# Half a group at a time: the first feed-forward layer of the first group in two halves of 256 rows

## The edit

The first group's first layer becomes 16 chunks of 256 columns (8 chunks for the first 256 rows, then 8 for the others), with banks used four deep (gate and up share one bank). It starts when the expert loop is over and the first half is there. The second half's sums, statistics, turns, product with W1 and norm leave the loop and stand between the first half's chunks on TensorE, VectorE and ScalarE. The first half's block numbers move too, `add_row_half(0)` goes from GpSimd to VectorE, the gathers of the second half of `y_first` move to blocks 44 to 46, and the weight panels' loads are let go at earlier conditions.

```diff
 NREST = NBLK - E
 JW = DK * P + H
-Y_AT = (31, 31, 32, 32, 33, 34, 35, 36)
-ROOT2_AT, ROW_AT, ROOT3_AT = (40, 46), (41, 46), (46, 46)
-ADD_AT, STAT_AT = (25, 28, 31, 36), (26, 29, 33, 37)
-TURN3_AT, HIGH3_AT, LOW3_AT, PART_AT, X3_AT = (30, 37), (31, 38), (32, 39), (33, 40), (34, 41)
-NORM_AT, TURN4_AT, HIGH4_AT, LOW4_AT = (43, 45), (44, 47), (45, 48), (46, 48)
+Y_AT = (30, 30, 31, 32, 44, 45, 46, 46)
+ROOT2_AT, ROOT3_AT = (40, 46), (45, 46)
+ADD_AT = (28, 31)
+TURN3_AT, HIGH3_AT, LOW3_AT, PART_AT, X3_AT = 33, 33, 34, 35, 37
+NORM_AT, TURN4_AT, HIGH4_AT, LOW4_AT = 42, 43, 44, 45
 PAN_DVE = tuple(range(16, 24))
-RESIDUAL_AT = (12, 13, 14, 15, 27, 30, 38, 40, 44, 47)
+RESIDUAL_AT = (12, 13, 14, 15, 26, 29, 36, 37, 42, 43, 44, 45)
+PAN_L1 = (2, 4, 5, 9, 11, 13, 15)
 NXG, NXG_OLD = 10, 6
 DOWN = 4
 NCHK = 11
...
         f_pe, f_act, f_h, f_hh, f_hl = ([sem(f"{k}{s}") for s in range(FK)] for k in
                                         ("f_pe", "f_act", "f_h", "f_hh", "f_hl"))
+        h_pe, h_act, h_up, h_high, h_low = pe_xT, act_p, dve_pn, act_xT, dve_s
+        H_PE, H_ACT, H_UP, H_HIGH, H_LOW = DK * NG, TG * NG, NG, DK * NG, NG
         f_w3, f_w3r = [sem("f_w3a"), sem("f_w3b")], sem("f_w3r")
         f_out, f_dma, f_even = sem("f_out"), sem("f_dma"), sem("f_even")
...
         def half_turned():
             return bank_first[:, :].rearrange("p (k n) -> p k n", k=DK)
+
+        def part_of(n):
+
+            q, m = n // FK, n % FK
+            return q, m, halves(q)[1]
+
+        def part_scratch(n):
+            return sg[:, (n // 2 + 1) % 3, (n % 2) * 2 * P:(n % 2 + 1) * 2 * P]
+
+        def pair_scratch(p):
+            return sg[:, (p + 1) % 3, :].rearrange("p (m n) -> p m n", m=2)
+
+        def first_up_done(eng, n):
+            eng.wait_ge(h_up if n < FK else f_h[n - FK], H_UP + n + 1 if n < FK else 1)
+
+        def first_low_done(eng, n):
+            eng.wait_ge(h_low if n < FK else f_hl[n - FK], H_LOW + n // 2 + 1 if n < FK else 2)
         def tiles(g):
             return lambda j: X[:, (g % NG) * TG + j, :]
...
                     load_raw(eng, panel_at.index(i))
-            eng.wait_ge(n_T4, 2)
-            for b in range(4):
-                eng.wait_ge(dma_ys[b], 16 * len(range(b, NBLK, 4)))
-
-            eng.wait_ge(b_y, NBLK)
+            eng.wait_ge(b_tx, NBLK)
             for n in range(NRAW, NPAN):
+                if n == 16:
+
+                    eng.wait_ge(n_x2, TG)
+                if n == 20:
+
+                    eng.wait_ge(n_T4, 2)
+                if n == FIRST_PAN + 4:
+
+                    for b in range(4):
+                        eng.wait_ge(dma_ys[b], 16 * len(range(b, NBLK, 4)))
+                    eng.wait_ge(b_y, NBLK)
                 if n == FIRST_PAN:
                     eng.wait_ge(f_pe[FK - 1], 1)
...
                 for q in range(2):
                     if i == ROOT2_AT[q]:
                         root_half(2, q)
-                    if i == ROW_AT[q]:
-                        add_row_half(q)
+                        if q == 1:
+                            add_row_half(q)
                     if i == ROOT3_AT[q]:
                         root_half(3, q)
...
             for b in range(4):
                 eng.wait_ge(dma_ys[b], 16 * len(range(b, NBLK, 4)))
             for g in range(NG - 1):
-                eng.wait_ge(n_T4, counted(g))
                 if g == 0:
+                    eng.wait_ge(b_tx, NBLK)
                     for j in range(TG):
-                        eng.wait_ge(f_h[2 * j], 1)
+                        first_up_done(eng, 5 + 2 * j)
                         gather_rows(1, range(TOPK * j, TOPK * j + TOPK))
                 else:
+                    eng.wait_ge(n_T4, counted(g))
                     gather_rows(g + 1, range(TOPK * TG))
                 root(2, g + 1)
                 add_row(g + 1)
...
                 eng.tensor_tensor(xTl_first[:, :, cs], half_turned(), xTh_first[:, :, cs].bitcast(F32),
                                   ALU.subtract).then_inc(low_done, 1)
+            def add_row_half(q):
+                ts, _ = halves(q)
+                eng.wait_ge(n_T, q + 1)
+                eng.wait_ge(act_setup, ACT_LATE + 2)
+                eng.tensor_tensor(X[:, ts, :], X[:, ts, :], crow[:, 0:1, :].to_broadcast([P, 2, D]), ALU.add).then_inc(n_row, 1)
+
             def x3_half(q):
                 eng.wait_ge(n_row, q + 1)
                 eng.wait_ge(ln_rstd[2], q + 1)
...
                 if i in RESIDUAL_AT:
                     residual(RESIDUAL_AT.index(i))
-                for q in range(2):
-                    for j in (2 * q, 2 * q + 1):
-                        if i == ADD_AT[j]:
-                            row_added(0, j)
-                        if i == STAT_AT[j]:
-                            row_statistics(0, j)
-                            if j % 2:
-                                variance_half(2, q)
-                    if i == LOW3_AT[q]:
-                        low_half(q, n_h3, n_l3)
-                    if i == X3_AT[q]:
-                        x3_half(q)
-                    if i == X3_AT[q] + 1:
-                        statistics3_half(q)
-                    if i == NORM_AT[q]:
-                        normalise4_half(q)
-                    if i == LOW4_AT[q]:
-                        low_half(q, n_h4, n_l4)
+                if i in ADD_AT:
+                    row_added(0, ADD_AT.index(i))
+                    row_statistics(0, ADD_AT.index(i))
+                if i == ADD_AT[1]:
+                    variance_half(2, 0)
+                if i == LOW3_AT:
+                    low_half(0, n_h3, n_l3)
+                    add_row_half(0)
+                if i == X3_AT:
+                    x3_half(0)
+                    statistics3_half(0)
+                if i == NORM_AT:
+                    normalise4_half(0)
+                if i == LOW4_AT:
+                    low_half(0, n_h4, n_l4)
+
+            def first_layer_up(n):
+
+                q, m, cs = part_of(n)
+                eng.wait_ge(*((h_act, H_ACT + n + 1) if q == 0 else (f_act[m], 2)))
+                eng.scalar_tensor_tensor(part_scratch(n), bank[n % 4][:, 2 * P:4 * P], colv[:, C_S2 + m:C_S2 + m + 1],
+                                         part_scratch(n), ALU.mult, ALU.mult).then_inc(h_up if q == 0 else f_h[m], 1)
+
+            def first_half_low(p):
+
+                _, cs = halves(0)
+                eng.wait_ge(h_high, H_HIGH + p + 1)
+                eng.tensor_tensor(hA[1][:, 2 * p:2 * p + 2, cs], pair_scratch(p), hA[0][:, 2 * p:2 * p + 2, cs].bitcast(F32),
+                                  ALU.subtract).then_inc(h_low, 1)
+
+            def second_half_low(m):
+
+                _, cs = halves(1)
+                eng.wait_ge(f_hh[m], 1)
+                eng.tensor_tensor(hA[1][:, m, cs], part_scratch(FK + m), hA[0][:, m, cs].bitcast(F32),
+                                  ALU.subtract).then_inc(f_hl[m], 1)
+
+            for j in range(2, TG):
+                row_added(0, j)
+            for j in range(2, TG):
+                row_statistics(0, j)
+            variance_half(2, 1)
+            first_layer_up(0)
+            first_layer_up(1)
+            low_half(1, n_h3, n_l3)
+            first_layer_up(2)
+            x3_half(1)
+            statistics3_half(1)
+            first_layer_up(3)
+            normalise4_half(1)
+            first_layer_up(4)
+            first_layer_up(5)
+            low_half(1, n_h4, n_l4)
+            first_half_low(0)
+            first_layer_up(6)
+            first_layer_up(7)
+            first_half_low(1)
+            first_half_low(2)
+            for m in range(FK):
+                first_layer_up(FK + m)
+                if m == 0:
+                    first_half_low(3)
+                else:
+                    second_half_low(m - 1)
+            second_half_low(FK - 1)
+            for t in range(len(RESIDUAL_AT), NT):
+                residual(t)
             own.done()
             def x2(g):
...
                         eng.wait_ge(f_hh[m - 1], g + 1)
                         eng.tensor_tensor(hA[1][:, m - 1, :], sg[:, (m - 1) % 3, :], hA[0][:, m - 1, :].bitcast(F32),
                                           ALU.subtract).then_inc(f_hl[m - 1], 1)
-                    if g == 0 and len(RESIDUAL_AT) + m < NT:
-                        residual(len(RESIDUAL_AT) + m)
                 if g == 0:
                     own.done()
                 for layer, h in ((1, hB), (2, hA)):
...
                         silu(i)
                 if i >= DOWN:
                     rows_out(i - DOWN)
-                for q in range(2):
-                    if i == HIGH3_AT[q]:
-                        high_half(q, n_T, n_h3)
-                    if i == HIGH4_AT[q]:
-                        high_half(q, n_T4, n_h4)
+                if i == HIGH3_AT:
+                    high_half(0, n_T, n_h3)
+                if i == HIGH4_AT:
+                    high_half(0, n_T4, n_h4)
```

(100 more changed lines are left out.)

## The program it belongs to

```python
x = x + tanh(g_xattn[0]) * L0_xattn(layernorm(x), ctx, ctx, Wq, bq, Wk, bk, Wv, bv)   # attention over 64 keys
x = x + tanh(g_ffn[0])   * L0_ffn(layernorm(x), gate_w, w1, w3, w2)                   # 16 experts, top 2, + identity
x = x + tanh(g_xattn[1]) * L1_xattn(layernorm(x), ctx, W, b)                          # x @ W1.T + mean part + b
x = x + tanh(g_ffn[1])   * L1_ffn(layernorm(x), ...)                                  # below

def L1_ffn(x):                                   # x: 2048 rows of 256, hidden size 1024
    h = silu((x @ w1.T) * s1) * ((x @ w2.T) * s2)
    h = gelu((h @ h1.T) * sh1)
    h = gelu((h @ h2.T) * sh2)
    return (h @ w3.T) * s3
```

## The kernel as it stood

| | |
|---|---|
| median of 3 runs | 499.99 us |
| profiled execution, own time / span | 495.56 us / 493.1 us |
| TensorE (PE) busy | 473.1 us, 96% |
| VectorE (DVE) busy | 314.3 us, 64% |
| ScalarE (ACT) busy | 217.5 us, 44% |
| GpSimd (POOL) busy | 148.1 us, 30% |
| first layer: gate on ScalarE (L1572), up on VectorE (L1295), 128x512 | 688 ns, 751 ns |
| 128x512: high part on ScalarE (L1541), low part on VectorE (L1165) | 0.59 us, 0.68 us |
| chain that ended last: PE / DMA / POOL / DVE | 78% / 4% / 3% / 2% |

### One profiled run, no edit

One profiled execution on the slowest core, in us unless ns is written; L12 is line 12 of the kernel. 1 busy time (PEld: TensorE's weight loads), 2 busy tenths in 40 slices (PEclk: granted clock), 3 DMA queues, 4 the chain that ended last, 5 costly groups with the idle time before them and its releaser, 6 DMA issues.

```text
span 493.1 us, 7864 instructions
## 1 busy us (share of the span) xinstructions
PE 473.1 (96%) x2754; PEld 407.6 (83%) x2754; DVE 314.3 (64%) x850; ACT 217.5 (44%) x444; POOL 148.1 (30%) x154
## 2 busy tenths in 40 slices
PE   8979989989898999999999999999999999999996
PEld 7868879989796788888878888987888898888886
DVE  4988979958575775575468647356964735554523
ACT  4679937765575955313362212245121124512110
POOL 1877677777812412010531201062120101000000
PEclk9999999998999999999999999999999999999998
DMA  8977535997526684311311310041121002022001
GB/s 287 370 269 253 168 95 165 310 287 220 175 89 194 229 264 157 86 43 45 117 55 43 92 58 2 0 129 48 59 85 44 1 1 85 23 64 85 23 1 50
DMA packets 34481, 58.82 MB, mean 119 GB/s; under 512 B 4545, under 2 KB 18369, under 8 KB 34370
## 3 DMA queue, kind: packets, MB, share of 16 engines
q1 hardware_dynamic: 29776, 47.12, 29.3%
q0 software_dynamic: 3840, 10.49, 7.4%
q10 hardware_dynamic: 818, 0.61, 0.5%
HBM read 47.85 MB, written 14.42 MB: 126 GB/s over the span
## 4 chain that ended last, share of the span: by engine, by line
PE 78%; DMA 4%; POOL 3%; DVE 2%; ACT 1%; issue 1%; POOLq 0%
PE bank L2037 24%; PE bank L2038 24%; PE bank L2006 6%; PE bank L2009 6%; PE bank L2070 3%; PE bank L2069 3%; PE bank L1612 3%; PE bank L1614 3%; PE bank L1613 3%; POOL xg_new L661 1%; PE bank L1849 1%; DMA xg_new<-xb_dram,perm 1%; DMA y_first<-ys_dram,slots 1%; PE bank L1852 1%; DMA xg<-xb_dram,perm 1%
## 5 line engine op out<-in xcount | busy, mean ns | idle before, releaser
L1586 ACT ACTIVATE sg<-bank,colv 128x512 f32<-128x512 f32 x64 | 44.1, 690 | 175.5 <-PE bank L2038 175.5
L2037 PE MATMUL bank<-Ah,Wr 128*128 128x512 f32 x256 | 100.1, 391 | 0.0
L2037 PE MATMUL bank<-Bh,Wr 128*128 128x512 f32 x256 | 99.9, 390 | 0.0
L2038 PE MATMUL bank<-Al,Wr 128*128 128x512 f32 x256 | 99.7, 389 | 0.0
L2038 PE MATMUL bank<-Bl,Wr 128*128 128x512 f32 x256 | 99.7, 389 | 0.0
L2037 PEld LDWEIGHTS bank<-Ah,Wr 128*128 128x128 f32 x256 | 48.0, 188 | 11.1 <-DVE Al L1299 0.6
L2037 PEld LDWEIGHTS bank<-Bh,Wr 128*128 128x128 f32 x256 | 48.1, 188 | 9.8
L2038 PEld LDWEIGHTS bank<-Bl,Wr 128*128 128x128 f32 x256 | 48.1, 188 | 9.8
L2038 PEld LDWEIGHTS bank<-Al,Wr 128*128 128x128 f32 x256 | 48.1, 188 | 9.7
L1312 DVE CAST Ah<-sg 128x512 fp32r<-128x512 f32 x32 | 13.6, 424 | 59.7 <-ACT sg L1586 59.7
L1612 PE MATMUL bank<-EL,turned 128*128 (+1 forms) x133 | 41.9, 315 | 0.3 <-ACT yb L1518 0.3
(11 more groups left out here) (298 smaller groups left out, 1021.9 us busy)
## 6 DMA issues: line engine op xcount, KB each, us to landing
Wraw<-panels SPq DMA_DIRECT2D x44, 256.0 KB, 4.1
stage<-panels SPq DMA_DIRECT2D x44, 256.0 KB, 2.6
ES<-experts SPq DMA_DIRECT2D x16, 384.0 KB, 5.9
ys_dram<-yb SPq DMA_DIRECT2D x47, 128.0 KB
ys_dram<-x SPq DMA_DIRECT2D x1, 1920.0 KB, 8.0
X<-x SPq DMA_DIRECT2D x3, 512.0 KB, 7.1
xb_dram<-xb SPq DMA_DIRECT2D x3, 512.0 KB, 4.5
out<-outb SPq DMA_DIRECT2D x3, 512.0 KB, 3.3
```

What stands on the lines that cost most here:

```text
L1586: eng.activation(sg[:, (8 * layer + m) % 3, :], bank[m % 4][:, :], ACT.Gelu, scale=colv[:, c + m:c + m + 1]).then_inc(f_act[m], 1)
L2037: mm(bank[m % 4][:, :], Wr[:, base:base + P], h[0][:, k, :], start=k == 0, stop=False)
L2038: ins = mm(bank[m % 4][:, :], Wr[:, base:base + P], h[1][:, k, :], start=False, stop=k == FK - 1 and not general)
```

## Expected

TensorE was taken to set the time, busy for 473.1 of 493.1 us. Savings of 7.4 us, less 0.7 us for finer multiplications and 3.5 us of new waits, gave about 3 us less: 497.0 us, between 492.0 and 501.5.

## On the chip

About level: a run takes 0.43% less time than it did.

The changed kernel takes 493.97 us (median of 17 runs, 492.66 to 497.02) beside 495.81 us for the kernel before (17 runs, the three from before the change among them). The ratio is 0.9957, 95% interval 0.9936 to 0.9977: about 2.1 us less, 0.4%, clear of the noise and far inside 2%.

What follows compares the result with a forecast made beforehand.

Steps and rivals of the forecast that it cites:

- The long wait and its low clock should vanish: 4.2 us: Expert loop near 110 us: TensorE's 2.8 us wait for VectorE and 1.4 us of half-speed multiplications behind it go.
- The other three waits, about 3.2 us.: Expert loop: TensorE's remaining waits, for products, low parts and added rows, go as the second half's sums and norms leave.
- 7.4 us of waits and clock: Expert loop: the whole forecast saving, from the long wait with its low clock and the other three waits.
- the turns and the product: Second half's turns and small product: they move and cost TensorE the same.
- 128 multiplications of 256 columns for 64 of 512, +0.7 us.: First layer on TensorE: finer multiplications, spaced 0.12 against 0.23 us, take 15.4 against 14.7 us.
- 3.5 us of new waits: First layer and next layer's start: second half's chain and ScalarE's late seventh gate make TensorE wait 3.5 us.
- The strongest way to the other side: Chain and ScalarE's backlog cost 9 us or more, a wait lowers the clock, 502 us; slower by over 2%: 0.03.

Runs made afterwards that it cites:

- the halves alone: The kernel before with only the new first layer in 16 chunks of 256 columns, second half's work, gathers, block numbers and panel loads as before: 495.87 us, ratio 0.9998.
- the last variant: The changed kernel with the second half's four gathers back at blocks 33 to 36 and the first half's constant-row addition back on GpSimd: 497.61 us, ratio 1.0036.

## Review

### Why the prediction was right in sign and size, and where one of its terms was not

**The main cause.** The change is a balance of two large sums. The expert loop ends 7.3 us earlier (the first layer begins at 144.40 instead of 151.71 us; about 9 us if one adds the 1.7 us that a low clock cost this execution early on), and the first layer takes 7.0 us longer. Another 0.44 us are saved outside the profiled span. What turns the balance into a gain is GpSimd's queue in the expert loop. That engine issues every indirect gather, one per 1.25 us, and in the kernel before it does so without a gap from 84 to 134 us. The change moves four gathers (5.0 us) behind block 43. With these four alone put back the changed kernel takes 497.89 instead of 493.97 us: all the gain is lost, and 2.3 us more against the kernel before's 495.55 us. The gather that TensorE then waits for goes out at 120.81 instead of 116.74 us. One addition (1.3 us) that also left the queue changes nothing when it is put back as well (497.61 us). The gathers could leave only because the sums that use their rows left the loop too: the kernel before has them at blocks 31 and 36.

The gathers are not the whole of it. With them back the layer still begins 4.1 us earlier than in the kernel before (147.66 us). Of that, 2.9 us are turns and a small product that now stand in the layer, and the first sum's new place is worth about 1.7 us (put back, it made the changed kernel take 495.67 us). The shares 3.9, 2.9 and 1.7 us make 8.5 of some 9 us. That they simply add is not shown, and no run moved the gathers in the kernel before.

**The sign, the net and the range.** Forecast were 497.0 us, 3 us less than the 499.99 us given, between 492.0 and 501.5. Measured were 493.97 us, inside that range, and 2.1 us less than the kernel before by the ratio. The three early runs of the kernel before stood high; over 17 runs it is 495.81 us, which is why the level was missed by 3 us while the difference was missed by one.

**"The long wait and its low clock should vanish: 4.2 us": the step that failed.** The cause of the wait was read rightly: VectorE stood 3.8 us for the first gathered rows of the experts' results. Wait and low clock did vanish (2.8 us and 0.66 before, a clock of 1.00 after), but they were not worth 4.2 us by themselves. With that wait alone taken out, the kernel before stayed where it was (496.24 against 495.80 us), and the chain of waits then ran from 105.7 to 127.7 us through GpSimd without a break. What TensorE was given there it had to wait for gathered rows (2.9 us) and for GpSimd's addition (2.2 us), and behind that wait the clock was low again (0.75 from 130 to 135 us). With the wait put back into the changed kernel, that kernel took 495.67 us, 1.7 us more, where the intervals still touch. The forecast read the wait's length and not what stood ready behind it, and GpSimd's queue was in none of its sentences. That the sum came out near is luck: the change also relieved that queue, which the forecast had at nothing and which was worth 3.9 us.

**"The other three waits, about 3.2 us."** The wait for the sum is gone with the second half's work, the one for the low part (1.1 us) has moved into the layer at 0.46 us, and the third, for a product, shrank: three waits of about 0.5 us are left. Some 1.0 us of waits for gathered rows came new. In sum the first layer starts 7.3 us earlier, about 9 us with the early clock allowed for. Forecast were 7.4 us of waits and clock. With the turns and the product, which the forecast rightly took as moved and not saved (2.9 us: 21.9 of the layer less 3.45 of waits and 15.5 of chunks), that would have been some 10 us.

**"128 multiplications of 256 columns for 64 of 512, +0.7 us."** Right in size: the spacing is 0.12 us, and with the halves alone the layer's multiplications took 15.5 against 14.9 us (the 64 wide ones stand 0.233 us apart on average, 0.24 us in the two rows that were read). The kernel with the halves alone took 495.87 us, which is no change; 0.45 us less outside the span hid half of what its trace shows.

**"3.5 us of new waits" from the chain and from ScalarE's backlog.** Right, and in the places named: 0.46 us ahead of the small product, 1.46 us ahead of the ninth chunk, 1.53 us ahead of the second layer, 3.45 us in all. The last is mostly ScalarE's backlog: with the seventh gate put ahead of the second half's last high part it fell to 0.40 us. With the halves alone 0.74 us of wait stand there, which the forecast did not separate. The 3.5 us were one estimate, not a sum of single waits, so that it was met to 0.1 us is partly luck.

**The strongest way to the other side**, a chain of 9 us or more with the low clock behind it, did not happen: the longest new wait is 1.53 us, and the granted clock stays at 1.00 from 100 to 170 us.

**Only the order of the gathers was free, and the clock follows the waits.** The gathers cannot simply go to an idle engine's queue: "DMA: Bandwidth & Descriptors" in the Trainium skill, section "Issuing engine by pattern", names GpSimd as the issuer for indirect transfers. In these traces all of them stand on GpSimd, and the change moves only their order. On the clock, "TensorE: Matmul & The Clock Gate" in the Trainium skill, section "What's actually happening", says that the throttled state is the default one and that activity releases it. The traces agree: after a wait of 2.8 us at 110 us the stretch shows 0.66 (a mean of the two levels, 1.2 and 2.4 GHz); in the kernel with only the long wait taken away, after 2.2 us at 129 us, the 256-column multiplications stood 0.21 instead of 0.12 us apart, at the lower level; and in the changed kernel, where no wait passed 1.6 us between 100 and 170 us, the clock stayed at 1.00. The length of one wait does not settle it: with the gathers put back a wait of 2.3 us at 125 us left the clock at 1.00.

**What stays open.** The gather that goes out one block earlier makes GpSimd wait for stored rows, 3.1 us in the changed kernel's execution and 0.6 to 2.1 us in others of its variants. What a gather left at block 31 would bring was not tried. What the second half's departure from TensorE and VectorE brings beyond the gathers and beyond the 2.9 us of moved work was not isolated, nor what makes the 0.44 us outside the span.

### What to carry to other kernels

Before a long wait is priced at its length, look whether another queue is issuing back to back beside it: if it is, the bottleneck engine can catch up with that queue a few blocks later, and the wait alone is worth little (here nothing of 2.8 us). Count the queue's work per block (here 1.25 us per gather against about 1.4 us of TensorE per block, so that each block's own gather leaves 0.15 us to spare and every extra one makes the queue late), and move the extra items to where the queue has nothing else to do. When work is moved from a full stage under another one, check the engine that serves both (here ScalarE) for an idle stretch at the turn: its backlog comes due at the next layer's first wait.

### What the runs showed of the hardware

A gather of 128 rows holds GpSimd for 0.95 us as a rule (0.94 to 1.26 us between 84 and 136 us in the kernel before) and the next follows 0.30 us later, while several earlier ones have not landed. The landing takes longer and varies more: in the gathers of the experts' results 3.1 to 5.2 us after the issue in the changed kernel (median 3.8) and 2.7 to 5.2 us in the kernel before (median 4.3), with the DMA engines busy at 0.6 to 1.0 in most stretches of 5 us there. "DMA: Bandwidth & Descriptors" in the Trainium skill, section "Anatomy of one DMA — SWDGE (gpsimd) path", fits 2.0 us plus the bytes at 436 GB/s; an estimate by that page for these 128 KB is 2.3 us. The measurements stand above it and decide here.

The granted clock differs from execution to execution in a part that no edit here touches: between 70 and 80 us it is 0.83 in the changed kernel's trace and in that of the last variant, and 1.00 in the six others. Over the 17 runs of the changed kernel the execution with a mean clock of 0.993 took 497.02 us and the fastest, at 1.000, 492.66 us, a spread twice as wide as the change's gain.
